# TensorE's and ScalarE's programs without loops, and a pair of steps brought by four products of 32 rows and 64 columns

### What does this kernel compute?

```python
xr, gate = split(x @ W_in.T);  xr = xr + t_emb[:, None, :]
xc = silu(causal_conv4(xr) + b_conv)
xn = (xc - mu) / sqrt(var + 1e-05) * ln_g + ln_b
Bm, Cm, dt = split(xn @ W_xproj.T, 3)
dt = tanh(dt @ W_dt.T + b_dt) * 0.01
Ad = 1.0 + dt * A
Bd = Bm * minimum(norm(xn), 1.0)
def step(h, inputs):
    ad, bd, xt, ct = inputs
    h = clip(h * ad[:, :, None] + bd[:, :, None] * xt[:, None, :], -10.0, 10.0)
    return h, einsum('bd,bdh->bh', ct, h)
y = scan(step) + D * xn
out = x + y * silu(gate) @ W_out.T
```

### What does the change do?

The loop helper of TensorE and ScalarE calls each chunk with its number as a constant, so both programs are written out in full. And each of the two products of a pair becomes two: rows 64r to 64r + 31 (batches 0 and 1) go to columns 0 to 63, rows 64r + 32 to 64r + 63 (batches 2 and 3) to columns 64 to 127. The blocks left out hold zeros.

```diff
-        def chunks_by_six(eng, one):
-
-            first = 3
-            for k in range(-3, first):
-                one(k, k % 2, k % 3)
-            turns = (NCH - 4 - first) // 6
-            with eng.Fori(0, turns) as i:
-                for n in range(first, first + 6):
-                    one(i * 6 + n, n % 2, n % 3)
-            for k in range(first + 6 * turns, NCH + 1):
+        def chunks_by_name(eng, one):
+
+            for k in range(-3, NCH + 1):
                 one(k, k % 2, k % 3)
...
                 for r in range(2):
-                    mm = pe.matmul(xb[(2 * p + r) % XB][:, :], uw[kp][64 * r:64 * r + 64, :, p],
-                                   xs[kp][64 * r:64 * r + 64, p, :], start=True, stop=True)
+                    for two in range(2):
+                        row, col = 64 * r + 32 * two, 64 * two
+                        mm = pe.matmul(xb[(2 * p + r) % XB][col:col + 64, :], uw[kp][row:row + 32, col:col + 64, p],
+                                       xs[kp][row:row + 32, p, :], start=True, stop=True, tile_position=(row, col))
                 mm.then_inc(x_bc, 1)
...
-            chunks_by_six(pe, one)
+            chunks_by_name(pe, one)
...
-            chunks_by_six(act, one)
+            chunks_by_name(act, one)
```

### What did one profiled run look like?

One profiled execution on the slowest core, in us unless ns is written; L12 is line 12 of the kernel. 1 busy time (PEld: TensorE's weight loads), 2 busy tenths in 40 slices (PEclk: granted clock), 3 DMA queues, 4 the chain that ended last, 5 costly groups with the idle time before them and its releaser, 6 DMA issues.

```text
span 1498.7 us, 31067 instructions
## 1 busy us (share of the span) xinstructions
PE 1414.0 (94%) x9696; PEld 862.0 (58%) x9696; DVE 1365.0 (91%) x2540; ACT 957.5 (64%) x2407; POOL 887.5 (59%) x777
## 2 busy tenths in 40 slices
PE   6589999999999999999999999999999999998884
PEld 6565656566665555656565565656556566554331
DVE  4599999999998999999899999989999999999993
ACT  4776676776666677666677766667776667775100
POOL 2146676667666666766666676666667666664212
PEclk8899999999999999999999999999999999999986
DMA  6333232333332233333323333322333333223300
GB/s 207 65 59 64 57 64 64 72 79 61 79 75 64 49 76 74 66 78 69 65 54 76 71 70 77 71 63 53 76 74 66 78 71 64 64 57 73 72 15 21
DMA packets 155799, 103.29 MB, mean 69 GB/s; under 512 B 74736, under 2 KB 142576, under 8 KB 155520
## 3 DMA queue, kind: packets, MB, share of 16 engines
q1 hardware_dynamic: 155648, 101.34, 31.1%
HBM read 23.71 MB, written 8.39 MB: 21 GB/s over the span
## 4 chain that ended last, share of the span: by engine, by line
PE 63%; DVE 29%; issue 5%; ACT 2%; POOL 1%; DMA 0%; ACTq 0%; POOLq 0%; SPq 0%; DVEq 0%
PE b_bank L400 17%; DVE w L1125 15%; PE y_ps L436 11%; PE o_ps L459 11%; DVE g L1130 11%; PE xb L421 9%; PE a_bank L400 6%; PE o_ps L473 3%; PE a_bank L505 1%; PE o_ps L452 1%; PE b_bank L484 1%; PE a_bank L413 1%; PE a_bank L484 1%; ACT taps L732 1%; PE o_ps L535 0%
## 5 line engine op out<-in xcount | busy, mean ns | idle before, releaser
L1125 DVE SCALAR_TENSOR_TENSOR w<-g,par,xb 128x512 f32<-128x512 f32 x1024 | 765.1, 747 | 42.0 <-PE xb L421 6.2
L1130 DVE TENSOR_SCALAR g<-w 128x512 f32<-128x512 f32 x1024 | 516.9, 505 | 25.8
L400 PEld LDWEIGHTS b_bank<-x_t,w_in_s 128*128 128x128 f32 x2944 | 349.3, 192 | 87.5 <-issue 85.7
L400 PE MATMUL b_bank<-x_t,w_in_s 128*128 128x128 f32 x2944 | 386.2, 281 | 1.1 <-ACT x_t L792 0.8
L436 PE MATMUL y_ps<-g,cw 128*32 128x512 f32 x2048 | 278.5, 616 | 6.0 <-DVE g L1130 5.7
L459 PE MATMUL o_ps<-w_out_s,yg 128*128 128x512 f32 x512 | 272.9, 628 | 3.4 <-POOL yg L1170 3.4
L732 ACT ACTIVATE taps<-b_bank,vec_s 128x128 f32<-128x128 f32 x960 | 254.8, 417 | 27.7 <-PE b_bank L400 25.4
L421 PE MATMUL xb<-xs,uw 64*128 64x512 bf16 x1024 | 225.7, 437 | 26.0 <-DVE w L1125 20.2
L252 POOL TENSOR_TENSOR cv<-taps 128x512 f32<-128x512 f32 x61 | 79.2, 1299 | 283.9 <-DVE w L1125 185.6
L421 PEld LDWEIGHTS xb<-xs,uw 64*128 64x128 bf16 x1024 | 73.4, 140 | 185.3 <-DVE w L1125 123.5
L257 POOL TENSOR_TENSOR cv<-cv,taps 128x512 f32<-128x512 f32 x122 | 149.4, 1225 | 17.3 <-POOL cv L252 7.6
(11 more groups left out here) (112 smaller groups left out, 1486.2 us busy)
## 6 DMA issues: line engine op xcount, KB each, us to landing
xs<-parts SPq DMA_DIRECT2D x512, 128.0 KB
x_in<-x_d SPq DMA_DIRECT2D x32, 256.0 KB
uw<-u_turned SPq DMA_DIRECT2D x512, 4.0 KB
x_res<-x_d SPq DMA_DIRECT2D x32, 256.0 KB
out_d<-o_sb SPq DMA_DIRECT2D x32, 256.0 KB
w_in_s<-w_in_d SPq DMA_DIRECT2D x4, 512.0 KB, 8.2
w_in_s<-w_in_d SPq DMA_DIRECT2D x1, 2048.0 KB, 15.7
w_out_s<-w_out_d SPq DMA_DIRECT2D x1, 2048.0 KB, 19.7
```

Source lines behind the costliest of these rows:

```text
L400: mm = pe.matmul(bank[:, TOK * s:TOK * s + TOK], w_in_s[:, c, col0 + chan(jh):col0 + chan(jh) + P], src[:, c, :], start=(c == 0), stop=(c ...
L1125: dve.scalar_tensor_tensor(out=w[:, :], in0=g[:, (t - 1) % RING, :], scalar=par[kp][:, 0, t:t + 1], in1=xb[t % XB][:, :], op0=ALU.mult, op ...
L1130: dve.tensor_scalar(g[:, t % RING, :], w[:, :], LIM, -LIM, ALU.min, ALU.max).then_inc(clipped, 1)
```

### What were the times without the change?

| | |
|---|---|
| time, median of 3 | 1500.07 us |
| profiled execution, time / span | 1500.46 / 1498.7 us |
| TensorE products, busy | 1414.0 us (94%), 9696 instructions |
| TensorE weight loads, busy | 862.0 us (58%), 9696 |
| VectorE busy | 1365.0 us (91%), 2540 |
| ScalarE busy | 957.5 us (64%), 2407 |
| GpSimd busy | 887.5 us (59%), 777 |
| chain that ended last | PE 63%, DVE 29%, issue 5%, ACT 2% |
| mean granted clock of TensorE | 0.974 |
| xb products (L421) | 1024, busy 225.7 us, mean 437 ns |
| instruction queues | 86 + 65 packets, 1.41 + 0.53 MB |

### Faster or slower?

New time over old: 1.0081, so slower.

The changed kernel takes 1512.31 us (median of 4 runs, 1511.07 to 1513.37) beside 1500.48 us for the kernel before (4 runs). The ratio is 1.0081, with a 95% interval of 1.0063 to 1.0098: it is slower by about 12 us.

The account below looks back on a forecast made before the run. The prediction took TensorE to bound the scan, busy 43.00 of 43 us. From 1500.1 us it took 13.6 for three loop jumps and added 0 for the four products: 1487 us, range 1467 to 1513.

Parts of the forecast that it names:

- The loops: TensorE's and ScalarE's loop over six chunks: writing it out removes three jumps back at 4.5 us each, 13.6 us.
- straight chunk: Chunk inside one turn of the loop, between raw copies: 42.96 us, set against 47.5 us over a jump.
- The four products: Each of 512 pairs, four products instead of two: no net change, within 0.04 us a pair, 20 us in all.
- two more, narrower loads: Weight loads of a pair on TensorE: the two added ones should cost 0 to 0.02 us.
- a shorter drain: End of a pair's products on TensorE: may give back the 0 to 0.02 us the added loads cost.
- The count of products: Two more products in a pair cost only their loading and start, 0 to 0.02 us.
- The side-by-side run of small tiles: TensorE: y_ps takes 1.00 us for eight passes in four column groups, so small tiles run side by side.
- the rival: Four products not fully overlapping, over one bank or shared columns: 0.07 us a pair, 36 us, near 1522; slower overall 0.25.
- Who bounds the kernel: The scan: TensorE bounds it, busy 43.00 of 43 us, while VectorE has 41.09.
- slack: VectorE in a chunk: 43 - 41.09 = 1.9 us, the most a shorter pair could win.
- the bet on the products: Splitting each pair into four products: counted as 0, within 0.04 us a pair either way.
- the sum: Whole kernel: 1500.1 - 13.6 for the jumps + 0 for the products = 1487 us, also the predicted time.

### Why was the prediction wrong?

The prediction was 1487 us, faster; measured were 1512.3 us, slower. The time lies just inside the stated range of 1467 to 1513 us, but the direction is wrong.

**The loops: right, with a chunk read too short.** The prediction took 4.5 us from each of three jumps back of TensorE's and ScalarE's loop, 13.6 us in all, and nothing for waits against registers or for fetching the long programs. With the programs written out and the pair left as it was, the kernel took 1487.9 us against 1500.2, 12.3 us less; and in the changed kernel the chunk that held a jump fell from 47.5 to 44.0 us. The jumps were priced a little high because the prediction's straight chunk of 42.96 us was a mean that held the shorter chunk behind the jump (42.4 us); a settled chunk takes 43.1 us, and the chunk behind a jump gives part of it back.

**The four products: the step that failed.** The prediction let "two more, narrower loads" add 0 to 0.02 us to a pair and expected a shorter drain to give it back. A pair grew from 0.37 to 0.43 us of the chain. The main cause of the slowdown is the width of 64 columns: a pair of products with 64 columns of weights holds TensorE for 0.42 to 0.43 us, one with 128 columns for 0.37 us, and nothing hides it. In the records a bf16 weight load of 64 columns takes 190 ns, where one of 128 columns took 140 ns, and a product 487 ns where it took 434. I read this as products that come later because their weights do. The trace does not show that: a product's record starts a few ns behind its load's, and the two grew by much the same, 50 and 53 ns.

These runs show that it is the width. With four products of 64 rows and 64 columns a load took 192 ns and the kernel 1513.0 us. With two products of 32 rows and 128 columns a load took 139 ns and the kernel 1484.9 us (one run). With two products of 32 rows and 64 columns, whether in different columns and one bank or in the same columns and two banks, a load took 190 ns and the pair 0.42 us (one run each). The sum then closes: 16 pairs of a chunk at 0.06 us are 0.96 us, and with the programs written out a chunk went from 43.02 us with two products to 43.94 us with four. With the loops kept the four products alone cost 26.1 us (1526.3 us against 1500.2).

VectorE is held longer by about what a chunk grew, but it is not the cause. One of its small operations grew from 0.15 to 1.24 us in most chunks of the changed kernel. With the loops kept and four products, settled chunks took the same 43.95 us while this operation stayed at 0.15 us and a clip was held for 1.50 us instead. And TensorE waits no longer for it: outside the pairs, TensorE's chunk is as long with four products as with two (37.11 and 37.15 us, from the starts of its products).

**The count of products: right.** That two more products beside two others cost 0 to 0.02 us holds: 0.42 us with two of 32 rows and 64 columns, 0.43 us with four. The side-by-side run of small tiles held as well. So the rival, products that wait for each other over a bank or over columns, did not come true. That its price, 0.07 us for a pair, is close to the measured 0.06 us is luck.

**How the step went wrong.** The rows read from the trace before had a load of 64x128 in bf16 (two in 0.14 us) and loads of 128x32 in fp32 (eight in 0.16 us), and I took 64 columns for something between or below. No row had a load of 64 columns in bf16. The Trainium skill has the rule in "TensorE: Matmul & The Clock Gate", section "Weight-path perf modes — Fast Weight Load (FWL) and DoubleRow": the fast weight load is on when there are 128 weight columns and the type is not fp32. The runs agree in direction and in what decides, since 128 columns were fast with 64 rows and with 32, and 64 columns slow with both. The Trainium skill's "TensorEngine Tiling (Array Packing)", section "Restrictions", says that column tiling disables the fast weight load; the runs fit that too, and cannot tell the number of columns from the tiling mode. Nor do they show that this mode, and not some other effect of the width, is at work.

Their size is another matter. The same page of the Trainium skill on TensorE puts a plain load at columns / 1.2 ns (section "LDWEIGHTS (loading the stationary operand)"), an estimated 53 ns for 64 columns, and the fast load at about twice the plain speed as measured there, for 128 columns also an estimated 53 ns. By that a load would not have grown; the traces show 50 to 53 ns (139 or 140 against 190 to 192), and the measurement decides.

**Who bounds the kernel: right, but with less room than was said.** The prediction said that TensorE does, as it reads busy 43.00 us of 43, and that VectorE has 1.9 us of slack in a chunk. TensorE does: with the programs written out, the pairs of a chunk take 5.87 us with two products and 6.84 us with four, and a chunk 43.02 and 43.95 us; nothing else in TensorE's chunk changes. But most of the 1.9 us are gaps of 0.02 to 0.03 us between VectorE's 64 scan operations. The chain was 82% VectorE with two products and 83% TensorE with four, so VectorE was close behind. A shorter pair could therefore have won little, while a longer one counted in full: the bet on the products was one-sided, and the middle of the prediction should have stood above the sum. How little is not measured, as no run had a shorter pair; an estimate is 0.2 to 0.4 us of a chunk, as one clip was still held for 0.81 us with two products, where others took 0.43 to 0.62. The profile of before hinted at it: its chain holds VectorE for 29% beside TensorE's 63%.

### What carries over to other kernels?

A narrower weight load need not be a cheaper one: before a product is cut by columns, measure one load of the new width and type, above all for a small group of products that stands between two other groups, where nothing hides it. The engine that fills most of the chain of waits need not set the pace: where two engines are close, the chain can change hands. Compare the distance between the same two instructions of an engine in two kernels: where it stays the same, that engine waits no longer in one than in the other. Where the engines are that close, making one faster wins little and making it slower costs all. When a change has two independent parts, price and run each alone: here one part, the written-out programs, was worth 12.3 us by itself and was hidden under the other. And take the length of a loop's pass from settled ones, not from the first behind a disturbance.

### What did the runs show of the hardware that was not expected?

- A bf16 weight load of 64 columns had a record of 190 to 192 ns, with 32 rows as with 64; one of 128 columns 139 to 140 ns, with 32 rows as with 64. Loads of 128x32 in fp32 took 106 to 110 ns in the same kernels; why these are short beside 190 ns wasn't tried. Shape and type do not settle a record alone: loads of 128x128 in fp32 had 192 ns in the input projection and 140 ns in a small group of four.
- Four loads and products in four tile positions, two pairs of them on one bank, filled 0.20 us (the loads) and took 0.43 us of the chain (the products), 0.01 us more than two.
- Six chunks of TensorE's and ScalarE's programs in a loop body cost 12.3 us over three jumps back, 4.1 us each, and straight code of 10720 products cost no wait for instructions that shows.
- VectorE's product of 128x1 elements took 0.15 us when no TENSOR_TENSOR of GpSimd ran beside it. When one did, it ended 0.01 to 0.02 us after GpSimd's and took 1.2 us: 26 of 32 times in the changed kernel and never in the kernel written out with two products.
